# A sandwich block: down products of the first token half in seven products per tile pair, and the second half's x2 made early

**Profiler page.** One profiled execution on the slowest core, in us unless ns is written; L12 is line 12 of the kernel. 1 busy time (PEld: TensorE's weight loads), 2 busy tenths in 40 slices (PEclk: granted clock), 3 DMA queues, 4 the chain that ended last, 5 costly groups with the idle time before them and its releaser, 6 DMA issues.

```text
span 562.8 us, 9089 instructions; the slowest of 8 cores (560.9 to 562.8 us)
## 1 busy us (share of the span) xinstructions
PE 541.0 (96%) x2640; PEld 249.7 (44%) x2640; DVE 329.0 (58%) x548; ACT 228.4 (41%) x345; POOL 295.6 (53%) x464
## 2 busy tenths in 40 slices
PE   8889999999999999999999999999999999999892
PEld 3444444444444444444444444444444444444341
DVE  4987846667895643354454653566544477436733
ACT  3667752134304554442332245554444554112221
POOL 2677773447628589500111669987888881010011
PEclk9999999999999999999999999999999999999997
DMA  8987428399996697345038714755666600910112
GB/s 231 340 190 175 165 36 116 54 167 153 206 159 125 150 164 116 60 143 194 39 75 154 123 60 90 98 76 76 87 99 91 95 5 2 282 55 37 76 75 75
DMA packets 18959, 66.32 MB, mean 118 GB/s; under 512 B 2272, under 2 KB 3936, under 8 KB 18144
## 3 DMA queue, kind: packets, MB, share of 16 engines
q0 software_dynamic: 8544, 31.46, 38.6%
q1 hardware_dynamic: 9936, 34.09, 17.4%
q10 hardware_dynamic: 432, 0.20, 0.2%
HBM read 80.42 MB, written 16.78 MB: 173 GB/s over the span
## 4 chain that ended last, share of the span: by engine, by line
PE 83%; POOL 7%; issue 4%; DVE 4%; ACT 1%; POOLq 0%; DVEq 0%; ACTq 0%
PE pb L479 10%; PE pc L479 9%; PE pb L393 9%; PE pa L393 9%; PE pa L479 8%; PE pa L537 6%; PE psc L479 5%; PE pc L537 5%; PE pb L554 4%; PE pc L554 4%; PE pb L537 3%; PE pc L365 2%; PE psc L554 2%; PE pa L554 2%; POOL r L1227 2%
## 5 line engine op out<-in xcount | busy, mean ns | idle before, releaser
L1223 POOL TENSOR_SCALAR r<-mv 128x1 f32<-128x1 f32 x32 | 6.7, 209 | 171.3 <-DVE mv L912 79.6
L393 PE MATMUL pb<-x2t,wgu 128*128 128x512 f16 x256 | 58.8, 379 | 0.0
L393 PE MATMUL pa<-x2t,wgu 128*128 128x512 f16 x256 | 58.8, 379 | 0.0
L1227 POOL TENSOR_TENSOR r<-r,nhf 128x1 f32<-128x1 f32 x64 | 36.9, 577 | 9.5
L393 PEld LDWEIGHTS pa<-x2t,wgu 128*128 128x128 f16 x256 | 24.6, 98 | 28.3
L393 PEld LDWEIGHTS pb<-x2t,wgu 128*128 128x128 f16 x256 | 24.6, 98 | 27.7
L537 PE MATMUL pc<-wd,h 128*128 128x512 f16 x144 | 32.1, 379 | 0.0
L537 PE MATMUL pa<-wd,h 128*128 128x512 f16 x144 | 32.1, 379 | 0.0
L992 ACT ACTIVATE jnk<-v,nb 128x1024 bf16<-128x1024 f32 x16 | 18.3, 1145 | 28.9 <-DVE v L686 26.7
L1314 POOL TENSOR_TENSOR wp<-wp,wp 128x512 f16<-128x512 f16 x22 | 29.2, 1330 | 0.0
L1313 POOL TENSOR_TENSOR ws<-ws,wp 128x512 f16<-128x512 f16 x22 | 27.1, 1231 | 3.2
(11 more groups left out here) (330 smaller groups left out, 1190.9 us busy)
## 6 DMA issues: line engine op xcount, KB each, us to landing
wp<-wgu POOLq DMA_DIRECT2D x22, 512.0 KB, 7.8
x<-xin SPq DMA_DIRECT2D x16, 512.0 KB, 8.1
xsp<-x SPq DMA_DIRECT2D x16, 512.0 KB, 6.1
wgu<-wgu POOLq DMA_DIRECT2D x16, 512.0 KB, 8.6
wd<-wdt POOLq DMA_DIRECT2D x6, 1024.0 KB, 17.1
wa<-wgu POOLq DMA_DIRECT2D x8, 512.0 KB, 10.2
x<-xsp SPq DMA_DIRECT2D x8, 512.0 KB, 9.2
out<-x SPq DMA_DIRECT2D x8, 512.0 KB, 3.7
```

The source lines that it names most:

```text
L393: i = e.matmul(ten[:, 512 * half:512 * half + 512], WGU[wslot(f)][:, 1024 * half + 128 * d:1024 * half + 128 * d + 128], X2T[:, 1024 * d + ...
L1227: e.tensor_tensor(dst[:, t:t + 1], dst[:, t:t + 1], NHF[:], ALU.pow).then_inc(*rows.up(name, t))
```

**Starting point.**

| what | value |
|---|---|
| time, median of 3 | 564.74 us (564.70 to 625.12) |
| profiled execution: its time, span | 564.34 us, 562.8 us |
| PE busy | 541.0 us, 96% |
| DVE, ACT, POOL busy | 58%, 41%, 53% |
| chain of waits: PE, POOL, DVE | 83%, 7%, 4% |
| load of a sixth of the down weights (wd), issue to landing | 17.1 us, median of 6 |
| load of one x1 tile back, store of one result tile | 9.2 us, 3.7 us |

**Computes.**

```python
def layer(x):
    a = layernorm(x)
    hologram = einsum('ts,sd->td', decay_matrix, circ_conv(a, bind_key))
    x1 = x + layernorm(a + gate * circ_corr(hologram, unbind_key))
    x2 = layernorm(x1)
    gate_, up = x2 @ (wg / 127).T, x2 @ (wu / 127).T      # 3072 hidden columns each
    h = silu(gate_) * up
    return x1 + layernorm(h @ (wd / 127).T)                # 3072 -> 1024
```

**Patch.** The down products of the first half become seven block products for each of four tile pairs, as those of the second half were, with one order of work for both halves. The differences of the down weights are now made for both halves at once: six operations of 2048 columns on VectorE before and between pairs 10 and 11 and just after them, and six more right after pair 11. The x2 tiles of the second half are scaled on ScalarE in the slots (six of eight), turned on TensorE and copied out there; the last two come after pairs 8 and 9. The load of the last sixth of wd moves behind all weight sums of the first half, as its place is used for x2 before. The weight sums of the second half's pair 0 move behind the product 6 of the last tile pair. Tokens, sums and the x1 tiles that come back lie in other places; the tiles 7 and 3 lie in strips inside h. In the last tile pair of the second half the statistics of tile 11 now stand ahead of the step that adds tile 15 to x1 (add_back).

The diff, cut to what acts on the order of the work:

```diff
-TSUM2 = ((0, 1), (2,), (3, 4), (5,), (6,), (7, 8), (9,), ())
-TSUM2_LATE = {2 + i: (10 + i // 3, (5, 6, 4)[i % 3]) for i in range(6)}
...
+X2 = {s + 5: t for s, t in RETR.items() if s + 5 < 64}
+TURN = {s + 7: t for s, t in RETR.items() if s + 7 < 64}
+X2T2 = {s + 8: t for s, t in RETR.items() if s + 8 < 64}
...
+            if s in TURN:
+                turn(TURN[s], x2t_a[TURN[s] - 1])
...
             if k == PAIRS[hf][0]:
-                e.wait_ge(*token_sum[hf, 3, 4])
+                e.wait_ge(*token_sum[hf, 3, 3])
...
-        def down(tl):
-            _, k0, k1 = DN[tl % 3]
-            for fc, lo in enumerate((0, 512)):
...
-                for f in range(NH):
-                    if fc == 0 and tl in (0, 4) and f >= 22:
...
-                    i = e.matmul(DN[tl % 3][0][:, lo:lo + 512], H[f][:, 128 * tl:128 * tl + 128],
-                                 WD[:, 1024 * f + lo:1024 * f + lo + 512], start=(f == 0), stop=(f == NH - 1), skip_group_check=True)
-                i.then_inc(*down_done.up(tl, fc))
-                if fc == 0:
-                    turn(ORD2[tl], x2t_a[ORD2[tl - 1]] if tl else x2t_a[7])
-            free[k0] = free[k1] = y_done[tl, 0]
...
+                if hf == 0 and j == 0 and p in (1, 2) and k % 2 == 0:
+                    e.wait_ge(*wd_in[k // 2][0])
+                i = e.matmul(BK[key][:, 0:256] if lo else BK[key][:, 0:hi], w, tw(p, k // 4)[:, k % 4, lo:hi],
+                             start=(first and k == 0), stop=(last and k == NH // 2 - 1), skip_group_check=True)
...
+        def down(hf):
+            half = range(6), range(6, 12)
+            p1(hf, 0); p1(hf, 1); p2(hf, 0); p5(hf, 0); p6(hf, 0); p2(hf, 1, half[0]); p7(hf, 0); p2(hf, 1, half[1]); p4(hf, 0); p3(hf, 0)
+            p5(hf, 1); p6(hf, 1); p1(hf, 2); p7(hf, 1); p2(hf, 2); p4(hf, 1); p3(hf, 1)
+            p5(hf, 2); p6(hf, 2); p1(hf, 3, half[0]); p7(hf, 2); p1(hf, 3, half[1]); p4(hf, 2); p3(hf, 2)
+            p5(hf, 3); p6(hf, 3); p2(hf, 3, half[0]); p7(hf, 3); p2(hf, 3, half[1]); p4(hf, 3); p3(hf, 3)
...
         for k in PAIRS[0]:
             pair(0, k)
-        for tl in range(8):
-            down(tl)
+            if k in (8, 9):
+                turn(6 + k, x2t_a[5 + k])
+        down(0)
+        free.update(pair_free[1, "start"])
         for k in PAIRS[1]:
             pair(1, k)
...
             (a0, b0, c0), (a1, b1, c1) = PAIR_BANKS[hf][k]
             e.wait_ge(*block_done[hf, k, 1, 2])
             if hf == 1 and k == 0:
-                e.wait_ge(*down_done[7, 1])
+                e.wait_ge(*prod_done[0, 3, 4, 0])
+                e.wait_ge(*stored[7][0])
+            if hf == 1 and k == 4:
+                e.wait_ge(*stored[3][0])
...
+        def down_weight_sums(p, q):
+
             if p == 5:
-                e.wait_ge(*wd_in[k // 2][0])
-                e.tensor_tensor(tw(5, k), tw(7, k), tw(1, k), ALU.subtract).then_inc(*down_sum.up(name, k, 5))
+                for i in (2 * q, 2 * q + 1):
+                    e.wait_ge(*wd_in[i][0])
+                if q == 0:
+                    for t in range(12, 16):
+                        e.wait_ge(*x2_done[t])
+                        e.wait_ge(*spilled[t][0])
+                e.tensor_tensor(tw(5, q), tw(7, q), tw(1, q), ALU.subtract).then_inc(*down_sum.up(5, q))
             elif p == 6:
-                e.wait_ge(*down_sum[name, k, 5])
...
+
+                e.wait_ge(*down_sum[5, q])
+                e.tensor_tensor(tw(7, q), tw(3, q), tw(7, q), ALU.subtract).then_inc(*down_sum.up(7, q))
             else:
-                e.wait_ge(*down_sum[name, k, 6])
-                e.tensor_tensor(tw(4, k), tw(2, k), tw(6, k), ALU.subtract).then_inc(*down_sum.up(name, k, 4))
-
...
+        def h_sums(hf, j, part, which):
...
-        def row_stats(j, t, i, n, src):
-
-            s = STA[:, 12 * j + (48 if t >= 12 else 0):][:, 0:6 * n]
+                a11, a12, a21, a22 = (hcol(hf, 22 + r, c + 128 * j, 128) for c in (0, 512) for r in range(2))
+                sums = [SH[hf * (1 + j % 2)][i][:, 1408:1536] for i in range(3)]
+                e.wait_ge(*part_done[hf, 11, "h", 2])
+            for i in which:
+                if i == 1:
+                    if hf == 0:
+                        e.wait_ge(*(prod_done[0, j - 1, 6, 0] if j else block_done[0, 10, 1, 3]))
+                    else:
+                        e.wait_ge(*(prod_done[1, j - 2, 3, 0] if j > 1 else block_done[1, 10 + j, 1, 3]))
+                    e.tensor_tensor(sums[0], a21, a22, ALU.add).then_inc(*h_sum.up(hf, j, part, 1))
+                elif i == 2:
+                    e.wait_ge(*h_sum[hf, j, part, 1])
+                    e.tensor_tensor(sums[1], sums[0], a11, ALU.subtract).then_inc(*h_sum.up(hf, j, part, 2))
+                elif i == 3:
+                    e.tensor_tensor(a21, a11, a21, ALU.subtract).then_inc(*h_sum.up(hf, j, part, 3))
+                else:
+                    e.wait_ge(*h_sum[hf, j, part, 2])
+                    if hf == 0:
+                        e.wait_ge(*(prod_done[0, j - 1, 3, 0] if j else block_done[0, 11, 1, 3]))
+                    e.tensor_tensor(sums[2], a12, sums[1], ALU.subtract).then_inc(*h_sum.up(hf, j, part, 4))
+
...
+            e.wait_ge(*prod_done[hf, j, 4, 0])
+            row_stats(hf, j, tb, 1, 2, b)
             if last:
-                row_stats(0, ta, 2, 4, c[:, 0:256])
-                e.wait_ge(*prod_done[j, 3, 256])
-                row_stats(0, ta, 3, 4, BK[DB[j]["d"]][:, 0:256])
-                add_back(ta, V[1], ((0, 512), (512, 768), (768, 1024)))
+                e.wait_ge(*prod_done[hf, j, 3, 0])
+                row_stats(hf, 0, ta, 2, 4, c[:, 0:256])
+                e.wait_ge(*prod_done[hf, j, 3, 256])
+                row_stats(hf, 0, ta, 3, 4, d)
+                add_back(tb)
+                add_back(ta, ((0, 512), (512, 768), (768, 1024)))
             else:
-                row_stats(j, ta, 1, 2, c)
-                add_back(ta, V[1])
+                add_back(tb)
+                e.wait_ge(*prod_done[hf, j, 3, 0])
+                row_stats(hf, j, ta, 1, 2, c)
+                if hf == 0 and j < 3:
+                    h_sums(0, j + 1, 0, (4,))
+                    h_sums(0, j + 1, 1, (4,))
+                if hf == 0 and j == 3:
+                    for i in range(4):
+                        token_sums(1, i, last=True)
+                add_back(ta)
...
         for k in PAIRS[0]:
+            if k == 10:
+                down_weight_sums(5, 0); down_weight_sums(6, 0)
+            if k == 11:
+                down_weight_sums(5, 1); down_weight_sums(6, 1)
+                h_sums(0, 0, 0, (1, 2, 3))
             pair(0, k)
-        for tl in range(8):
-            if tl % 2 == 1:
-                e.wait_ge(*x2t_a[ORD2[tl]])
-                token_sums(1, tl // 2)
-            down(tl)
+        h_sums(0, 0, 1, (1, 2, 3))
+        down_weight_sums(5, 2); down_weight_sums(6, 2)
+        for q in range(3):
+            down_weight_sums(7, q)
+        for q in range(3):
+            down_weight_sums(4, q)
+        h_sums(0, 0, 0, (4,))
+        h_sums(0, 0, 1, (4,))
+        for j in range(4):
+            tile_pair(0, j)
+            if j in (0, 1):
+                for i in (2 * j, 2 * j + 1):
+                    if i == 0:
+                        e.wait_ge(*x2t_a[15])
+                    token_sums(1, i)
...
-            e.activation(x2t3[:, :, 128 * (t % 8):128 * (t % 8) + 128], pt3, AF.Identity, bias=0.0,
-                         scale=1.0).then_inc(*x2t_a.up(t))
+            if t < 8:
+                dst = x2t3[:, :, 128 * t:128 * t + 128]
+            else:
+                o = 2048 * (t % 4) + 1024 * (t // 4 - 2)
+                dst = X2N[:, o:o + 1024].rearrange("p (d t) -> p d t", d=ND)
+                e.wait_ge(*spilled[8 + t % 4][0])
+            e.activation(dst, pt3, AF.Identity, bias=0.0, scale=1.0).then_inc(*x2t_a.up(t))
...
+            if s in X2:
+                if X2[s] == 8:
+                    e.wait_ge(*fold_strip["diff"])
+                x2_scale(X2[s], *([turned[X2[s] - 2]] if X2[s] >= 10 else []))
+            if s in X2T2:
+                x2t_out(X2T2[s])
...
                 if hf:
-                    down(7)
+                    scale_row(0, 3, 3)
                 else:
...
         for k in PAIRS[0]:
             pair(0, k)
-        x2_scale(ORD2[0], silu_part[0, 11, 1])
-        for tl in range(8):
-            if tl == 0:
-                e.wait_ge(*block_done[0, 11, 1, 3])
-            x2t_out(ORD2[tl])
-            if tl < 7:
-                down(tl)
-                x2_scale(ORD2[tl + 1], turned[ORD2[tl]])
+            if k == 8:
+                x2t_out(14)
+                x2_scale(15, turned[13])
+            if k == 9:
+                x2t_out(15)
+        down(0)
         for k in PAIRS[1]:
...
-        load_wd(5)
         weight_sums(0, 10, 0)
         weight_sums(0, 10, 1)
         load_wd(4)
         weight_sums(0, 11, 0)
         weight_sums(0, 11, 1)
```

(155 more changed lines are left out.)

311 lines of the change are left out of this document (106 added, 205 removed).

**Predicted.** The prediction took TensorE to bound the kernel where the change acts. Savings of 10.4, 0.9 and 2.4 us and 6 us of returning waits gave 564.7 - 10.4 - 0.9 - 2.4 + 6 = 557.0 us, between 551.5 and 562.5 us.

**Outcome.** Slower: a run takes 1.9% more time than it did.

The kernel takes 575.93 us (median; 573.93 to 576.58) against 564.72 us: a ratio of 1.019, 95% interval 1.017 to 1.021. It is slower, where 557.0 us were forecast. Some executions were slow, with the cores of a die at a lower granted clock (625.12 us of the kernel before, 644.2 us in experiment 2); they are left out of the ratios, and they move a median given here by at most 0.4 us. The profiled execution took 576.02 us, its slowest core (core 6) spans 574.5 us; of before 564.34 and 562.8 us. The eight cores, which lay within 1.9 us before, now span 567.0 to 574.5 us.

The account below looks back on a forecast made before the run.

Parts of the forecast that it names:

- Fewer matmuls, 10.4 us, and the 0.9 us of idle time: First half's down stage: 336 matmuls instead of 384 save 10.4 us, and the stage's 0.9 us of idle time goes too.
- The tail, 2.4 us: End of the kernel: tile 11's statistics, put ahead of adding tile 15, can start 2.4 us sooner, and the end follows.
- The eight turns (transposes of x2 tiles on TensorE) only move: The eight turns move into earlier stages that TensorE fills as well, so they give nothing.
- About 2 us of waiting for the last load of down weights: First half's down stage: the last wd load lands near 250 us, wanted from 247.6 us, so about 2 us of waiting.
- VectorE's sums after pair 11 and ScalarE's extra scalings and copies mostly hide, 1 us: VectorE's sums after pair 11 and ScalarE's added scalings and copies should mostly hide behind other work, costing 1 us.
- About 3 us at the start of the second half: Start of second half: GpSimd's weight sums and rows of tiles 7 and 3 delay ScalarE freeing a bank, about 3 us.
- The strongest way to the other side: GpSimd stays behind through the second half's pairs and scalings hold up the slots' silus; waits exceed the saving, near 569 us.

Follow-up runs that it names:

- experiment 2: The changed kernel with GpSimd making the rows of tile 7 between the two weight sums of the second half's pair 0; 571.75 us, ratio 1.012 to before.

**Why the prediction was wrong.**

The main cause: the change saves what it should on TensorE, 13.7 us, but TensorE now waits in three places for small steps that stand too late in the programs of the other engines, or behind a slow store. On the slowest core this costs about 26 us: 6.8 in the slots, 6.1 in the down stage of the first half, 12.9 at the start of the second half. With the same operations in another order, and with the x1 tile 7 in another place, the kernel took 558.78 us instead of 575.93, against 564.72 before the change. That is 17.1 us back, and 1.8 us above the 557.0 us of the forecast: the saving was there, and the price of the waits was wrong.

The steps of the forecast, one by one:

- *Fewer matmuls, 10.4 us, and the 0.9 us of idle time: right.* The down stage of the first half needs 72.5 us for its 336 matmuls; with the better order it took 72.5 us, TensorE busy throughout.
- *The tail, 2.4 us: right.* From the last product to the end it was 10.7 us before and 8.3 us after, as tile 11's statistics no longer wait for the addition of tile 15.
- *The eight turns (transposes of x2 tiles on TensorE) only move: right.* The six in the slots cost 2.7 us there once they no longer waited.
- *About 2 us of waiting for the last load of down weights: wrong, none was seen.* The load was issued at 243.50 us and landed in 9.2 us, not in the 17.1 us of the page, and TensorE came to it after it had landed. The 17.1 us are a median of six unlike loads. In the kernel before, four took 13.0 to 22.9 us, beside other transfers, and the last two, in the stage in which the moved load stands, 10.0 and 9.2 us, with no other transfer issued meanwhile.
- *VectorE's sums after pair 11 and ScalarE's extra scalings and copies mostly hide, 1 us: this step failed most plainly.* They cost 13 us. In the slots it was 6.8 us: the turn of a tile stood two slots behind its scaling, and ScalarE reached the scaling late, behind a square, a copy and a silu. In the down stage it was 6.1 us, 4.0 idle for two of ScalarE's copies and 2.1 of lower clock. Runs show both. With the turns two slots later alone the kernel took 568.59 us, 7.3 us less. With the copies ahead of ScalarE's scalings the down stage still took 77.5 to 79.6 us, as it then waited for a sum on VectorE that stood behind the token sums (sums of x2 tiles for the second half's block products); with the token sums moved off that path as well it took 72.5 us on all cores. ScalarE's and VectorE's busy shares, 0.44 and 0.65 in the slots, gave no warning; what counted was what stood ahead of the operation that TensorE waited for.
- *About 3 us at the start of the second half: right place, size four times too small; 12.9 us on the slowest core.* The forecast named the chain there: GpSimd makes weight sums, then the rows of tiles 7 and 3 (factors per token), and only then can ScalarE scale these tiles and free a bank. This chain cost about twice what was counted: with the store that follows out of the way, the stage was still 5.4 to 7.5 us longer than before, core by core. And the forecast missed a second chain. Tile 7's x1 lies in strips in the place of the second half's h, so VectorE's first product waits until it is stored. By the page's 3.7 us that store had ample time, but two weight loads of 512 KB issued just ahead of it made it 8.4 to 12.1 us. With tile 7 in another place alone the kernel took 570.31 us, with the two loads issued later alone 570.64 us, each about 5.5 us less, and in both the cores, 7.5 us apart in the change, came within 2.6 us of each other.
- *No term for the clock.* On the slowest core 8.0 us of idle time at that start had 4.9 us of longer busy time behind it, most of it at half clock. This differed by core: after the same wait of 2.9 us the clock fell on four cores and stayed on three.
- *The strongest way to the other side* had two parts. GpSimd late through several pairs did not happen: it was late once, at the start, and in the better order the later pairs fill TensorE (128.10 of 128.10 us). Scalings that hold up the silus in the slots did not happen either; it was the other way round, a silu and other steps held up the scalings, and TensorE waited for these.

What stays open: about 7 us at the start of the second half. The trace of the better order puts them on the rows of tile 3, which stand behind weight sums, the rows of tile 7 and two load issues on GpSimd (a wait of 4.05 us and the low clock after it); no run took that away by itself, so this part is read from the trace and not shown by a run. With the rows of tile 7 ahead of the second weight sum alone the kernel took 571.75 us, and the wait went from tile 7 to tile 3.

**What to carry to other kernels.**

When a change frees time on the engine that bounds the kernel, list for each of its new waits what stands ahead of the releasing instruction in that engine's program, and count the delay from there; a busy share of a half says nothing of it. At the joint of two stages expect a row of such waits, of which removing one uncovers the next: here the gains of single edits did not add up. If a place is reused after a store, or a load moves, take the landing time from single transfers with the same traffic around them, not from the page's median.

**What the runs showed of the hardware.**

- In the changed kernel a store of 512 KB from the sync queue lands in 2.6 us in the median of 13, but in 8.4 to 12.1 us, over the cores, where two loads of 512 KB are issued on the GpSimd queue some 2 us ahead of it. Whole instead of in strips of 512 bytes it then took 7.8 to 9.6 us. In strips, with the loads issued later, it landed in 4.1 us. The Trainium skill ("DMA: Bandwidth & Descriptors", "Queues, rings and completion order") says that a DMA engine takes turns between its queues by packets; that agrees with a store that slows from 4.1 to between 8.4 and 12.1 us when another queue has loads in flight, though no run here shows the turns themselves.
- A load of 1 MB on the GpSimd queue landed in 9.2 and 10.0 us in the kernel before when no other transfer was issued meanwhile, and in 13.0 to 22.9 us beside others.
- After 4.40 us of idle time TensorE's clock was half for about 5 us (four matmuls step on in 1.71 instead of 0.86 us), as it was after waits of 4.05 and 5.1 us; after the waits of up to 1.9 us in the slots the granted clock stayed at 1.00. In between it differed from core to core of one execution: after a wait of 2.5 us in the down stage of the changed kernel it fell on seven cores and stayed on core 2, and after a wait of 2.9 us at the start of the second half it fell on cores 3, 4, 6 and 7 and stayed on cores 0, 1 and 5.
